# Row scaling behind the last attention unit, and another sharing of the projection banks

**Profiler page.** One profiled execution on the slowest core, in us unless ns is written; L12 is line 12 of the kernel. 1 busy time (PEld: TensorE's weight loads), 2 busy tenths in 40 slices (PEclk: granted clock), 3 DMA queues, 4 the chain that ended last, 5 costly groups with the idle time before them and its releaser, 6 DMA issues.

```text
span 3253.6 us, 72496 instructions
## 1 busy us (share of the span) xinstructions
PE 3124.1 (96%) x30020; PEld 1831.8 (56%) x30020; DVE 2331.3 (72%) x4747; ACT 2054.9 (63%) x2453; POOL 1283.4 (39%) x586
## 2 busy tenths in 40 slices
PE   7999999999999999999999899999999999999998
PEld 3444444777777777777777644444444444444443
DVE  5655546788888888888888756666666666666665
ACT  2223333999999999999999745554555555555543
POOL 1000000999999999999999800000000000000000
PEclk9999999999999999999999899999999999999999
DMA  4564853222222222222222230000000000000000
GB/s 150 192 212 138 265 190 125 59 62 81 81 81 81 81 80 81 81 80 81 80 81 76 64 136 26 27 27 26 26 26 26 26 25 12 15 26 26 26 26 26
DMA packets 194193, 246.16 MB, mean 76 GB/s; under 512 B 16960, under 2 KB 135936, under 8 KB 191872
## 3 DMA queue, kind: packets, MB, share of 16 engines
q1 hardware_dynamic: 193920, 242.25, 23.9%
HBM read 148.87 MB, written 92.80 MB: 74 GB/s over the span
## 4 chain that ended last, share of the span: by engine, by line
PE 80%; DVE 9%; POOL 5%; ACT 3%; issue 2%; DMA 1%; SPq 0%; ACTq 0%; POOLq 0%
PE f_py L1925 20%; PE f_ph L1902 20%; PE q_pm L903 15%; PE a_acc L1305 6%; PE a_pst L1276 5%; PE a_pw L311 5%; POOL a_prob_lo L1532 4%; PE a_pwo L1258 4%; DVE u_mx L330 4%; ACT a_prob_hi L1369 2%; PE a_pst L1281 1%; ACT a_prob L1359 1%; PE a_pw L316 1%; PE f_ph L1887 1%; PE q_pt L893 1%
## 5 line engine op out<-in xcount | busy, mean ns | idle before, releaser
L1532 POOL TENSOR_TENSOR a_prob_lo<-a_prob,a_prob_hi 128x2048 f16<-128x2048 f32 (+2 forms) x448 | 1190.3, 2691 | 110.6 <-ACT a_prob_hi L1369 110.3
L330 DVE TENSOR_REDUCE u_mx<-a_pw 128x1 f32<-128x512 f32 x1184 | 745.3, 657 | 143.4 <-PE a_pw L316 83.7
L1359 ACT ACTIVATE a_prob<-a_pst,a_lift,w_exp_scale 128x1024 f32<-128x1024 f32 (+1 forms) x640 | 705.8, 1125 | 104.8 <-PE a_pst L1276 44.0
L1925 PE MATMUL f_py<-f_w,f_act 128*128 128x512 f16 x3048 | 699.4, 379 | 2.9 <-DMA f_w<-w_parts 1.5
L1369 ACT ACTIVATE a_prob_hi<-a_prob 128x2048 f16<-128x2048 f32 (+2 forms) x448 | 587.0, 1310 | 0.0
L1859 ACT ACTIVATE f_hidden_work<-f_ph,w_turn,w_fold 128x512 f32<-128x512 f32 x256 | 199.2, 778 | 598.8 <-PE f_ph L1902 598.2
L1305 PEld LDWEIGHTS a_acc<-u_vt,a_prob_hi 128*128 128x128 f16 x9216 | 423.8, 96 | 141.9 <-POOL a_prob_lo L1532 58.5
L241 POOL TENSOR_TENSOR s_ve<-s_mv,s_eps 128x4 f32<-128x4 f32 x31 | 8.8, 284 | 1237.7 <-DVE s_mv L227 1237.7
L1925 PEld LDWEIGHTS f_py<-f_w,f_act 128*128 128x128 f16 x3048 | 297.6, 98 | 350.4 <-DVE f_act L1767 4.1
L1276 PE MATMUL a_pst<-u_qp,u_kp 98*128 98x256 f16 (+1 forms) x2560 | 461.8, 262 | 30.2 <-ACT a_prob L1359 27.5
L1305 PE MATMUL a_acc<-u_vt,a_prob_hi 128*128 128x33 f16 x9216 | 448.1, 178 | 40.5 <-POOL a_prob_lo L1532 27.9
(11 more groups left out here) (197 smaller groups left out, 4069.2 us busy)
## 6 DMA issues: line engine op xcount, KB each, us to landing
qk_parts<-q_stage SPq DMA_DIRECT2D x128, 256.0 KB, 3.5
u_qp<-qk_parts SPq DMA_DIRECT2D x192, 128.0 KB, 2.9
u_kp<-qk_parts SPq DMA_DIRECT2D x192, 128.0 KB, 3.3
v_parts<-q_vstage SPq DMA_DIRECT2D x16, 1056.0 KB, 5.3
u_vt<-v_parts SPq DMA_DIRECT2D x32, 528.0 KB, 4.1
q_x<-in_L_attn_h_dram SPq DMA_DIRECT2D x16, 1024.0 KB, 9.9
q_raw<-in_L_ffn_W_dram SPq DMA_DIRECT2D x16, 1024.0 KB, 7.8
u_xr<-in_L_attn_h_dram SPq DMA_DIRECT2D x64, 256.0 KB, 3.1
```

The costliest lines, as they stand in the source:

```text
L330: dve.tensor_reduce(out, src[:, 0:n * len(heads)].rearrange("p (h n) -> p h n", n=n), AX_X, ALU.max).then_inc(units.released, 1)
L1359: act.activation(prob[:, k % PR, :, off:QC], pst[:, k % 2, :, off:QC], ACT.Exp, scale=exp_scale, bias=lift[:, :]).then_inc(exp_done, 1)
L1532: pool.tensor_tensor(prob_lo[:, first % HR:first % HR + steps, :, off:QC], prob[:, first % PR:first % PR + steps, :, off:QC], prob_hi[:, f ...
L1925: last = pe.matmul(py[:, t, :], act_r[:, f % AR, b, t * P:(t + 1) * P], w2_of(a, f), start=(f == 0 and j == 0), stop=(f == NF - 1 and j == ...
```

**Timings so far.**

| | before |
|---|---|
| median of 3 runs | 3253.97 us (3252.93 to 3256.59) |
| profiled execution | 3255.36 us, its span 3253.6 us |
| TensorE (PE) busy | 3124.1 us, 96% of the span |
| VectorE (DVE) busy | 2331.3 us, 72% |
| ScalarE (ACT) busy | 2054.9 us, 63% |
| GpSimd (POOL) busy | 1283.4 us, 39% |

**Computes.**

```
x = x + layernorm(attention(layernorm(x)) @ Wo)      # 8 batches, 1024 x 512, 16 heads of 32, causal
hidden = x @ W1 + b1                                  # 512 -> 2048
act = relu(hidden + phase * w_imag * sin(theta + 0.1 * hidden) * 0.1)
x = x + layernorm(act_of(layernorm(x)) @ W2 + b2)     # 2048 -> 512
```

**Modification.** The four row scalings move from slot 14 of the last unit to the third slot of DRAIN (slot NS + 2), and the four turns of the fed rows move from DRAIN's slots 1 to 4 to its slots 4 to 7. Before, tiles 3, 4, 5 and 6 each had a `pst` bank of their own (5 and 6 those of the turns, once these were done) and tiles 2 and 7 were in `pwo`. After, the turns have banks 2 and 3 to themselves, tiles 3 and 6 use bank 0, tiles 4 and 7 bank 1, and tiles 2 and 5 `pwo`; from tile 5 on, a tile waits for the output of the tile three before it. The waits of the first hidden and output products name the last users of the banks accordingly.

```
-OWN_BANK = {3: 0, 4: 1, 5: 2, 6: 3}
+OWN_BANK = {3: 0, 4: 1, 6: 0, 7: 1}
...
-    FEED_LOAD, FEED_STATS, FEED_SCALE = 0, 6, 14
-    FEED_TURN = {NS + 1 + n: n for n in range(KT)}
+    FEED_LOAD, FEED_STATS, FEED_SCALE = 0, 6, NS + 2
+    FEED_TURN = {NS + 4 + n: n for n in range(KT)}
...
             def project(i, before, b, t, g, stage, parity):
                 n = QT * (i + b) + t
-                if g == 0 and stage is DRAIN and t in OWN_BANK:
+                if g == 0 and stage is DRAIN and t in (3, 4):
                     pe.wait_ge(exp_done, NS * UNITS * BATCH)
-                    if OWN_BANK[t] >= 2:
-                        pe.wait_ge(feed.tr_lo, OWN_BANK[t] + 1)
-                elif g == 0 and stage is DRAIN and t > max(OWN_BANK):
-                    wait(pe, y_done, n + min(OWN_BANK) - t)
+                elif g == 0 and stage is DRAIN and t > 4:
+                    pe.wait_ge(y_done, n - 2)
...
         attended = Attended(pv_done, NS * UNITS * BATCH,
-                            [turned_last, turned_last, (y_done, tiles + 4), (y_done, tiles + 5)],
-                            [(y_done, tiles + 6), (y_done, tiles + 7), (o_done, NC * UNITS * BATCH),
-                             (y_done, tiles + 8)])
+                            [turned_last, turned_last, (y_done, tiles + 7), (y_done, tiles + 8)],
+                            [(feed.tr_lo, KT), (feed.tr_lo, KT), (o_done, NC * UNITS * BATCH),
+                             (y_done, tiles + 6)])
```

**Estimate beforehand.** TensorE was taken to set the time at the end of about 40 us between attention and feed-forward; resuming 6.9 us earlier, with small waits after, it ends projections at 1875.5 against 1882.4 us: 3247.0 us, range 3244.3 to 3250.5.

**After the run.** About level: a run takes 0.18% less time than it did.

The changed kernel takes 3248.47 us (median of 22 runs), the kernel before 3254.51 us in the same comparison: ratio 0.9982, 95% interval 0.9976 to 0.9988, or 6.0 us less. Two of the 22 runs of the kernel before took far longer (3724.32 and 6275.79 us), and the ratio leaves them out. The forecast was 3247.0 us in a range of 3244.3 to 3250.5.

The account below looks back on a forecast made before the run.

Parts of the forecast that it names:

- The main cause: Between attention and feed-forward: four scalings (10.75 us) in VectorE's in-order queue precede what TensorE needs, leaving it idle 8.39 us.
- TensorE resumes 6.9 us earlier: After tile 1's projection: with the scalings gone, statistics, root and normalisation end near 1849.6 us, so TensorE resumes 6.9 us earlier.
- The scalings in their new place: After tile 2's end: scalings start about 1857.3 us, the first two wait out GpSimd, and normed comes near 1861.4.
- 0.7 us of waiting ahead of the first turn: At the first turn: TensorE arrives at 1860.7 us, normed comes near 1861.4, so it waits 0.7 us.
- The third turn's bank: At the third turn: VectorE, late with tile 3's statistics, two outputs and this bank, costs 0.9 us more.
- Two banks for turns and three for tiles cost nothing more: In the remaining projections and turns: they follow closely, and the new sharing of banks adds no time.
- The sum: At the last projection's end: forecast at 1875.5 us against 1882.4 before, 6.9 us less.
- The weight load behind the last tile's store: Behind the last tile's store: this load moves along with the earlier end, and the feed-forward is unchanged.
- the case called likeliest: Whole kernel: faster by over 0.2%, given chance 0.57, against 0.37 for within 0.2% and 0.06 for slower by over 0.2%.
- The way to the other side: In the new place: scalings meet GpSimd as badly, take 10.7 us to 1868.0, TensorE ends at 1882.0 or later: 3256 us.

**Why the prediction was right, and where its sum was off.**

**The main cause, as predicted.** In the kernel before, the four row scalings stood in VectorE's in-order queue ahead of tile 1's statistics and of the normalisation that TensorE's next weighing needs. They took 10.75 us for four beside GpSimd's prob_lo instructions (single ones up to 4.3 us, where the median is 0.54), and TensorE sat idle 8.39 us. The change moves them behind that point: TensorE's wait shrinks to 1.71 us and it resumes 6.7 us earlier, and the kernel takes 3248.47 us instead of 3254.51. With the scalings alone put back, it took 3254.18 us, with a wait of 8.42 us.

**Why the scalings were long.** The prediction took it from the trace that they must wait for GpSimd's instructions. With the scalings left in their old place but written in a form that reads three stretches and writes one, four took 2.93 us beside an equally busy GpSimd, and the kernel 3247.16 us with no instruction moved. It is the form together with GpSimd's work, not the amount of work. (That form leaves out 2 of 512 columns.)

**Place counts, not VectorE's time.** With the scalings one step ahead of their new place, still beside GpSimd but behind the normalisation that TensorE needs, they took 8.37 us, and the kernel still 3248.24 us.

**TensorE resumes 6.9 us earlier:** measured 6.7, counted from the start of GpSimd's last stretch. This term was right.

**The later turns.** With the scalings moved, the old banks kept and the turns only one slot later, the kernel took 3252.50 us: TensorE waited 2.68 us for the scalings ahead of the first turn, and its clock stood at the lower level (0.50) for about 6 us behind that. The later turns of the change avoid this wait. Whether the shared banks are needed too is not shown.

**The scalings in their new place** were forecast from 1857.3 to 1861.4 us, the first two waiting out GpSimd. The end was right (about 1861.3), but by luck, as two errors cancelled. The start was wrong: tile 2's statistics began at 1858.54, and the scalings at 1859.44, 2 us later than forecast. From TensorE's resumption to the end of tile 2 the forecast had 6.7 us; it took 8.3, because the first half of tile 3 (1.3 us) stands ahead of the second half of tile 2, and because tile 2's first half took 2.02 us at the low clock and not 1.3. The trace of the kernel before had both already: there this stretch took 9.0 us, with a turn of 0.5 us in it. The length was wrong too: by 1859.44 GpSimd was all but done (1859.60, forecast 1860.2), no scaling waited it out, and the four took 1.89 us and not 4.1. The forecast of 0.7 us of waiting ahead of the first turn failed: the trace shows no wait there, as TensorE came to it only at 1861.46.

**The third turn's bank:** forecast 0.9 us of waiting behind VectorE, measured 0.96.

**"Two banks for turns and three for tiles cost nothing more":** this step missed. TensorE waited 0.57 us for tile 4's output, whose bank tile 7 now takes. The loop runs the first half of tile 7 ahead of the second half of tile 6, so that half could not fill the wait.

**The sum.** The end of the projections was forecast at 1875.5 us and came at 1876.22; 6.9 us were promised up to there, 6.15 came (6.35 if both traces are counted from the start of GpSimd's last stretch). TensorE's resumption brought about 6.7 of them; from there to the first hidden product it then needed 26.19 us, where the kernel before needs 25.80 and the forecast had 25.9. In that last stretch the forecast had left out the 0.57 us of the shared bank and 0.7 us of low clock in tile 2's first half, and had counted 0.7 us for a wait that did not come; that its length came out nearly right is again a cancelling. The weight load behind the last tile's store moved along, as forecast (first output product 6.8 us earlier), and the feed-forward was unchanged. In the medians 6.0 us are left, 0.18%: the time lies in the range, but the case called likeliest, faster by more than 0.2%, was narrowly missed, and the interval (0.12 to 0.24%) takes in that line. A gain of 7 us on 3254 stood so near it that the chances should have been closer to even.

**The way to the other side** (the scalings held up for 10.7 us in their new place too, 3256 us) did not come: GpSimd's work ends just as they start, which owes much to their starting 2 us later than forecast. Scalings held up there would have delayed the first turn. One step earlier in the queue they took 8.37 us and cost nothing: VectorE was idle for 6.38 us there, and the rest replaced the 1.89 us that they take in their new place.

**What to carry to other kernels.**

In an in-order queue, ask of every instruction that nobody needs soon what stands behind it, and put it where its engine would be idle; its own length then hardly matters. If an instruction's single durations differ by factors (0.54 against 4.3 us), look for the engine that it must take turns with, and try another form of it before moving it. The form tried here left out 2 of 512 columns; whether one that computes all of them is as quick was not measured. When work is moved later, move what consumes it later too, or the wait changes its place, and the clock may fall behind it: here, with turns only one slot later, 2.5 us of a gain of about 6 were left.

**What the runs showed of the hardware.**

The scaling was measured in two forms. In its plain form one that runs undisturbed takes 0.54 us for 512 elements, and four in a row take 1.89 us. In the form that reads three stretches of 170 elements and writes 510 in a row, one takes 0.80 us for 510, and four in a row take 2.93 us, beside a busy GpSimd and without being held up:

```profile
L1526 DVE TENSOR_SCALAR s_work<-s_x,s_mv,s_rstd x4: 794/796/797, 1841.3 to 1843.4; 128x510 f32<-128x510 f32 x4
```

The Trainium skill's page "VectorE: DVE Perf Modes", section "What auto-detection actually checks", makes the two-port mode depend on the outermost dimensions of source and destination being both even, or equal; three and 510 are neither, and both the 0.80 us and the missing hold-up agree with it.

A row of line 234 in a short window of the trace before shows what the hold-up costs one instruction; with it stands the row of GpSimd's instructions of 2048 elements, of which one takes 4.18 us (count, then busy us and mean ns), about as long:

```profile
L234 DVE TENSOR_SCALAR s_work<-s_x,s_mv,s_rstd x1: 4279/4279/4279, 1848.7 to 1848.7; 128x512 f32<-128x512 f32 x1
...
L1532 POOL TENSOR_TENSOR a_prob_lo<-a_prob,a_prob_hi 128x2048 f16<-128x2048 f32 x5 | 20.8, 4184 | 0.0
```

GpSimd itself loses little: its nine instructions took 27.19 us beside four scalings in the plain form that took 8.37 us, and 26.67 us beside four in the other form.

TensorE's clock fell also behind a short wait. These are the stretches of the changed kernel around the 1.71 us wait (from and to, length, then busy us of PE, PEld, DVE, ACT, POOL with counts; granted clock of TensorE, where 1.00 is 2.4 GHz and 0.50 is 1.2 GHz; DMA share; GB/s):

```profile
1845.00:1848.00 3.00, 3.00 (x53) 2.25 (x51) 1.52 (x6) 2.89 (x2) 3.00 (x1) 1.00 0.12 44
1848.00:1851.00 3.00, 1.29 (x34) 1.13 (x33) 2.33 (x9) 3.00 (x4) 3.00 (x2) 1.00 0.00 0
1851.00:1854.00 3.00, 2.83 (x58) 2.16 (x57) 0.85 (x2) 3.00 (x4) 3.00 (x2) 0.54 0.56 173
1854.00:1857.00 3.00, 3.00 (x35) 1.62 (x34) 0.00 (x0) 0.24 (x1) 3.00 (x2) 0.89 0.02 7
```

It was granted 0.54 from 1851 to 1854 though TensorE was busy again from 1850.03. Tile 2's first half, six matrix products, took 2.02 us there in the chain of waits, against 1.3 us at full clock. In the kernel before, the clock stood at the lower level behind the wait of 8.39 us too:

```profile
1857.00:1860.00 3.00, 3.00 (x74) 2.94 (x71) 0.93 (x3) 1.21 (x2) 0.00 (x0) 0.50 0.53 172
1860.00:1863.00 3.00, 3.00 (x38) 1.73 (x35) 0.00 (x0) 1.03 (x2) 2.41 (x2) 0.77 0.02 8
```

There too tile 2's first half took 2.02 us in the chain of waits. Read microsecond by microsecond, the lower level begins between 1851 and 1852 in both kernels and ends between 1861 and 1862 before, between 1854 and 1855 after. So the shorter wait shortened the low stretch and did not remove it.
